# A four-layer graph network on one core: rests of three, two or one edge slots stored as a pair and a single

### Which function is being tuned?

```python
h = relu(layernorm(x)); x = x + cosine attention over edges (softmax of Hn[row].Hn[col], sum of attn * H[col])
h = relu(layernorm(x)); x = x + two GAT convolutions (4 heads of 16, then 1 head of 64)
h = relu(layernorm(x)); x = x + GCN convolution (sum over edges of norm * (h @ W)[src])
# fourth layer, over edges with a type 0..3:
hs, hd = h[src], h[dst]; cat = concat([hd, hs])
gate = sigmoid(cat @ r[etype])
att_feat = leaky_relu(cat @ Wa_w.T + Wa_b); a_sc = sum(att_feat * a[0])
att_n = segment_softmax(a_sc, dst)
h_N = segment_sum(hs * att_n * gate, dst)
x = x + leaky_relu(concat([h, h_N]) @ lin_w.T + lin_b)
```

### What was edited?

Full chunks of a block are now its largest degree divided by 4, rounded down (at least 2; a block of degree 32 or more keeps a full chunk for its rest). The rest of 0 to 3 slots is split: a pair if it is 2 or 3, a single if it is odd. Pairs and singles lie in tables of their own, and chunk n of the short pass joins pair n with single n: three slots of two blocks. The short pass updates two `state` rows for each chunk, with a softmax maximum of its own for each, and in the relation pass loads three rows of `own` for a chunk and not one. ScalarE writes the pairs and singles in the first 49 turns of the cosine pass (three DMAs for each block); SyncE no longer writes the short chunks, writes one block between its two list loads and the others behind them, and takes three destination blocks for a turn and not two. In the relation pass the sum of the gathered and the node's own part (`feat`) is made by two matmuls with the identity into PSUM instead of one VectorE addition, in both the full and the short pass.

```diff
-SHORT = 2
-SHORT_AT = CHUNKS
+PAIR = 2
+REST = PAIR + 1
 UNUSED_AT = BLOCKS + 16
-TABLE = SHORT_AT + UNUSED_AT + BLOCKS
+PAIRS_AT = CHUNKS
+ONES_AT = PAIRS_AT + UNUSED_AT + BLOCKS
+TABLE = ONES_AT + UNUSED_AT + BLOCKS
...
-PAIRS_OF = BLOCKS // WRITTEN
+DST_EACH = 3
+DST_FIRST = BLOCKS % DST_EACH
+DST_TURNS = BLOCKS // DST_EACH
+REST_EACH = 2
+REST_TURNS = BLOCKS // REST_EACH
+LEAST_TURNS = REST_TURNS + 1
...
-PARTS = (Part(SLOTS, 0, 0, CHUNKS // RING - 2, True), Part(SHORT, SHORT_AT, 5, -(-BLOCKS // RING), False))
+PARTS = (Part(SLOTS, 0, 0, CHUNKS // RING - 2, True), Part(REST, PAIRS_AT, 5, -(-BLOCKS // RING), False))
...
+                ch.link(ts(nch[:, 2:3], dmax[:, 0:1], float(WIDE), float(SLOTS - 1), ALU.is_ge, ALU.mult))
+                ch.link(tt(nch_i[:, :], dmax[:, 0:1], nch[:, 2:3], ALU.add))
+                ch.link(nc.vector.tensor_single_scalar(nch_i[:, :], nch_i[:, :], 2, ALU.logical_shift_right))
+                ch.link(ts(dmax[:, 1:2], nch_i[:, :], float(LEAST), None, ALU.max))
+                ch.link(ts(nch[:, 0:1], dmax[:, 1:2], float(SLOTS), None, ALU.mult))
+                ch.link(tt(nch[:, 0:1], dmax[:, 0:1], nch[:, 0:1], ALU.subtract))
+                ch.link(ts(nch[:, 0:1], nch[:, 0:1], 0.0, None, ALU.max))
+                ch.link(ts(dmax[:, 2:3], nch[:, 0:1], float(PAIR), None, ALU.is_ge))
+                ch.link(ts(nch[:, 1:2], dmax[:, 2:3], float(PAIR), None, ALU.mult))
+                ch.link(tt(dmax[:, 3:4], nch[:, 0:1], nch[:, 1:2], ALU.subtract))
...
+def write_rest(nc, eng, lists, b, written):
+
+    row_i, tab, rows = lists.row_i, lists.chunk_tab, lists.rows
+    place = eng.value_load(row_i[0:1, 7, bass.ds(b, 1)], min_val=1, max_val=WCH - 1)
+    pair = eng.value_load(row_i[0:1, 6, bass.ds(b, 1)], min_val=PAIRS_AT, max_val=ONES_AT - 1)
+    eng.dma_start(tab[bass.ds(chunk_at(nc, pair), 1)].rearrange("a p c -> p a c"),
+                  rows[:, bass.ds(b, 1), bass.ds(place, 1), 0:lists.crow].rearrange("p a b c -> p (a b) c"))\
+        .then_inc(written, 16)
+    one = eng.value_load(row_i[0:1, 10, bass.ds(b, 1)], min_val=ONES_AT, max_val=TABLE - 1)
+    off = eng.value_load(row_i[0:1, 11, bass.ds(b, 1)], min_val=0, max_val=PAIR)
+    n = lists.one_cols
+    eng.dma_start(tab[bass.ds(chunk_at(nc, one), 1), :, 0:n].rearrange("a p c -> p a c"),
+                  rows[:, bass.ds(b, 1), bass.ds(place, 1), bass.ds(off, n)].rearrange("p a b c -> p (a b) c"),
+                  allow_slow_non_contiguous=True).then_inc(written, 16)
+    eng.dma_start(tab[bass.ds(chunk_at(nc, one), 1), :, n:n + 1].rearrange("a p c -> p a c"),
+                  rows[:, bass.ds(b, 1), 0, lists.crow - 1:lists.crow], allow_slow_non_contiguous=True)\
+        .then_inc(written, 16)
 
 
 def written_before(sp, lists, b, row):
...
+def load_list(sp, part, r, i, tab, columns, s):
+
+    sp.wait_ge(r.list_used[s], (i + 1) * PER_STAGE)
+    sp.sem_inc(r.tick, 1)
+    first = lambda base: bass.ds(i * RING + (base + s * PER_STAGE), PER_STAGE)
+    if r.apart:
+        for to, base, cols in ((r.pairs, PAIRS_AT, r.pair_cols), (r.ones, ONES_AT, r.one_cols)):
+            sp.dma_start(to[s][:, :, :], tab[first(base), :, 0:cols].rearrange("a p c -> p a c"))\
+                .then_inc(r.list_in[s], 16)
+    else:
+        sp.dma_start(r.lists[s][:, :, :], tab[first(part.base), :, 0:columns].rearrange("a p c -> p a c"))\
+            .then_inc(r.list_in[s], 16)
+
+
+def load_meta(sp, lists, part, r, i):
+
+    sp.sem_inc(r.tick, 1)
+    block = lists.crow - 1
+    for j, (base, col) in enumerate(((part.base, block),) if part.whole else ((PAIRS_AT, block), (ONES_AT, lists.one_cols))):
+        sp.dma_start(r.meta[:, j, :], lists.chunk_tab[bass.ds(i * RING + base, RING), 0, col:col + 1]
+                     .rearrange("a c -> c a"), allow_slow_non_contiguous=True).then_inc(r.meta_in, 16)
+
+
...
+                both = sp.value_load(lists.ctl_i[0:1, 7:8], min_val=WRITE_TURNS + 1, max_val=WRITE_TURNS + DST_TURNS - 1)
                 with sp.Fori(0, WRITE_TURNS) as i:
                     b = FIRST + i * WRITTEN
                     sp.wait_ge(src_written, written_before(sp, lists, b, 5) * 16)
-                    sp.sem_inc(r.tick, 1)
-                    load_lists(nc, sp, lists, part, r, i, lists.chunk_tab, r.columns, False)
-                    write_blocks(nc, sp, lists, b, b + WRITTEN, src_written)
+                    load(i, 0)
+                    write_blocks(nc, sp, lists, b, b + 1, src_written)
+                    load(i, 1)
+                    write_blocks(nc, sp, lists, b + 1, b + WRITTEN, src_written)
+                write_blocks(nc, sp, k.at_dst, 0, DST_FIRST, dst_written)
                 sp.wait_ge(src_written, written_before(sp, lists, BLOCKS, 5) * 16)
                 sp.sem_inc(r.tick, 1)
                 with sp.Fori(WRITE_TURNS, both) as i:
-                    load_lists(nc, sp, lists, part, r, i, lists.chunk_tab, r.columns, False)
-                    b = (i - WRITE_TURNS) * WRITTEN
-                    write_blocks(nc, sp, k.at_dst, b, b + WRITTEN, dst_written)
+                    b = (i - WRITE_TURNS) * DST_EACH + DST_FIRST
+                    load(i, 0)
+                    write_blocks(nc, sp, k.at_dst, b, b + 1, dst_written)
+                    load(i, 1)
+                    write_blocks(nc, sp, k.at_dst, b + 1, b + DST_EACH, dst_written)
                 one_block(nc, sp)
                 with sp.Fori(both, n) as i:
-                    load_lists(nc, sp, lists, part, r, i, lists.chunk_tab, r.columns, False)
-                pair = sp.value_load(lists.ctl_i[0:1, 4:5], min_val=1, max_val=PAIRS_OF - 1)
-                with sp.Fori(pair, PAIRS_OF) as j:
...
+                with act.Fori(0, REST_TURNS) as i:
+                    for q in range(RING):
+                        weight(i, q)
+                        write_rest(nc, act, (lists, k.at_dst)[q // REST_EACH], i * REST_EACH + q % REST_EACH, rest_written)
...
+                def top_of(q, rows, blk):
+                    return ts.add(nc.vector.tensor_reduce(flat_row(top, blk),
+                                                          e[:, q % 2, rows, :].rearrange("p s h -> p h s"), AX, ALU.max))
+
+                def less_top(q, rows, n_of, blk):
+                    return nc.vector.tensor_tensor(e[:, q % 2, rows, :], e[:, q % 2, rows, :],
+                                                   bc(top[:, bass.ds(blk, 1), :], [P, n_of, heads]), ALU.subtract)
 
                 def maxima(q, after):
                     ts.wait(after)
-                    return ts.add(nc.vector.tensor_reduce(top[:, bass.ds(b[q], 1), :].rearrange("p b h -> p (b h)"),
-                                                          e[:, q % 2, :, :].rearrange("p s h -> p h s"), AX, ALU.max))
+                    n_a = top_of(q, mine, b[q])
+                    if part.whole:
+                        return n_a
+                    ts.wait(n_a)
+                    ts.add(less_top(q, mine, A + 1, b[q]))
+                    n_b = ts.add(nc.vector.tensor_copy(e[:, q % 2, S + 1, :], flat_row(top, b_one[q])))
+                    ts.wait(n_b)
...
+                    row = lambda blk: state[:, bass.ds(blk, 1), 0:HW].rearrange("p b f -> p (b f)")
+                    n_a = ts.add(nc.vector.tensor_tensor(row(b[q]), chunk_sum[:, :], old[:, :], ALU.add))
+                    if part.whole:
+                        return n_a
+                    ts.wait(n_a)
+                    ts.wait(old_state(q, S + 1, b_one[q]))
+                    return ts.add(nc.vector.tensor_tensor(row(b_one[q]), prod[:, PAIR, :], old[:, :], ALU.add))
...
+        p_feat = [m.ps(f"p_feat{z}", [P, S, D]) for z in range(2)]
...
+                    for j in range(OWNS):
+                        sp.dma_start(own[:, q, j, :], k.own_tab[bass.ds(b[q] if j < A else b_one[q], 1)]
+                                     .rearrange("a p c -> p (a c)")).then_inc(own_in[q], 16)
...
-                def features(q):
-                    z = q % 2
-                    dve.wait_ge(r.landed[q], i * (16 * S) + 16 * S)
-                    dve.wait_ge(own_in[q], i * 16 + 16)
-                    nc.vector.tensor_tensor(feat[:, q, :, :], r.got[:, q, :, 0:D],
-                                            bc(own[:, q, 0:D].unsqueeze(1), [P, S, D]), ALU.add)\
-                        .then_inc(feat_ready, 1)
-
...
-                    nc.scalar.activation(relu[:, q, :, :], feat[:, q, :, :], ACT.Relu).then_inc(relu_ready, 1)
+                    nc.scalar.activation(relu[:, q, :, :], p_feat[q % 2][:, :, :], ACT.Relu).then_inc(relu_ready, 1)
...
+                def features(q):
+                    z = q % 2
+                    pe.wait_ge(r.landed[q], i * (16 * S) + 16 * S)
+                    pe.wait_ge(own_in[q], i * (16 * OWNS) + 16 * OWNS)
+                    pe.wait_ge(relu_ready, i * RING + (q - 1 + FEATS))
```

(122 more changed lines are left out.)

393 lines of the change are left out of this document (204 added, 189 removed).

### Where does the old version spend its time?

How to read it: one execution, slowest core, us unless ns; L and a number is a source line. 1 busy time by engine, 2 the same in 40 slices (tenths; PEclk the granted TensorE clock), 3 DMA queues, 4 the chain that set the end, 5 groups by cost and what they waited for, 6 DMA issues and landing times. The chain is left out here.

```text
span 12392.0 us, 101967 instructions
## 1 busy us (share of the span) xinstructions
PE 1755.4 (14%) x5630; PEld 1128.8 (9%) x5630; DVE 6005.0 (48%) x20460; ACT 1616.5 (13%) x5549; POOL 8725.7 (70%) x8906
## 2 busy tenths in 40 slices
PE   8200000000010000000000000012111033333334
PEld 6200000000000000000000000001100022222223
DVE  9974333333535455454444444222222257777765
ACT  0100000000010000000000000001100034444443
POOL 4475776777567777776777777677777757777765
PEclk9855555555555555555555555555555555555555
DMA  0021344233112222221111111122222134444442
GB/s 20 15 62 12 28 27 26 29 29 28 20 28 34 34 34 34 35 34 26 29 28 29 29 29 29 23 52 65 63 52 50 28 100 108 107 107 107 107 100 62
DMA packets 1008769, 576.30 MB, mean 47 GB/s; under 512 B 758522, under 2 KB 857899, under 8 KB 1008217
## 3 DMA queue, kind: packets, MB, share of 16 engines
q0 software_dynamic: 310656, 410.75, 18.7%
q1 hardware_dynamic: 585123, 100.92, 4.9%
q10 hardware_dynamic: 112816, 63.15, 1.7%
HBM read 487.69 MB, written 86.35 MB: 46 GB/s over the span
## 5 line engine op out<-in xcount | busy, mean ns | idle before, releaser
L1154 POOL DMA_INDIRECT got<-gat_tab,list x3280 | 3121.6, 952 | 1151.7 <-issue 968.9
L1154 POOL DMA_INDIRECT got<-rel_tab,list x1640 | 1645.7, 1003 | 653.1 <-issue 448.5
L1154 POOL DMA_INDIRECT got<-h_tab,list x1640 | 1567.7, 956 | 613.6 <-issue 496.0
L1154 POOL DMA_INDIRECT got<-gcn_tab,list x1640 | 1563.8, 954 | 571.7 <-issue 495.5
L1823 DVE TENSOR_REDUCE chunk_sum<-got 128x64 f32<-128x256 f32 (+1 forms) x436 | 239.7, 550 | 1443.4 <-DMA got<-gcn_tab,list 1311.2
L1251 DVE TENSOR_TENSOR prod<-got,h_all 128x256 f32<-128x256 f32 (+1 forms) x436 | 178.9, 410 | 1275.0 <-DMA got<-h_tab,list 1056.2
L1512 DVE COPY e<-top 128x4 f32 (+1 forms) x872 | 185.2, 212 | 1110.8 <-DMA got<-gat_tab,list 865.7
L2344 PE MATMUL p_gate<-got,ident 128*128 128x256 f32 (+1 forms) x872 | 510.3, 688 | 1384.3 <-DVE gate L2181 1383.7
L1688 ACT ACTIVATE p<-e 128x20 f32<-128x20 f32 (+3 forms) x872 | 185.4, 213 | 3646.1 <-DVE e L1531 3480.9
L1757 PE MATMUL p_t<-ident,hg 128*128 128x128 f32 x98 | 24.6, 428 | 3972.3 <-DVEq L1635 2012.4
L2181 DVE COPY_PREDICATED gate<-is_t,own 128x256 f32<-128x256 int32 (+1 forms) x1308 | 552.2, 422 | 44.9 <-issue 35.2
(11 more groups left out here) (503 smaller groups left out, 8107.9 us busy)
## 6 DMA issues: line engine op xcount, KB each, us to landing
own<-own_tab SPq DMA_DIRECT2D x436, 160.5 KB, 2.4
got<-gat_tab,list POOLq DMA_INDIRECT x3280
rel_tab<-rows ACTq DMA_DIRECT2D x98, 386.0 KB, 2.7
got<-h_tab,list POOLq DMA_INDIRECT x1640
got<-gcn_tab,list POOLq DMA_INDIRECT x1640
got<-rel_tab,list POOLq DMA_INDIRECT x1640
own_tab<-own ACTq DMA_DIRECT2D x98, 160.5 KB, 3.2
chunks_dst<-rows_dst SPq DMA_DIRECT2D x480, 4.5 KB
```

What stands on the lines that cost most here:

```text
L1154: pool.indirect_dma_start(r.got[:, q, j, :], None, table, at(r.lists[s][:, c, j:j + 1]))\
```

### How long did it take before?

| what | before |
|---|---|
| median of 3 runs | 12394.74 us |
| the profiled execution | 12393.72 us, span 12392.0 us |
| GpSimd (POOL) busy | 8725.7 us, 70% |
| VectorE (DVE) busy | 6005.0 us, 48% |
| TensorE (PE), ScalarE (ACT) busy | 1755.4 us, 1616.5 us |
| gathers | 8200, which is 5 passes of 1640 |
| TensorE's granted clock in the passes | 0.50 of full speed |

### What happened to the run time?

Run time went down by 3.1%.

The changed kernel took 12016.33 us (median of 4 runs, 12011.98 to 12020.89) against 12397.78 us before: ratio 0.9693, 95% interval 0.9676 to 0.971, 381 us less.

A forecast was written before the change was run, and what follows sets the result against it. The prediction took GpSimd, issuing one gather after another, to bound the edge passes. It summed 285 us saved, 95 added and 100 won back to about 290 less: 12110 us, range 12010 to 12220.

The forecast's parts named there:

- Time follows the number of gathers: All five edge passes: GpSimd's gathers set the time; 1596 a pass for 1640, 220 fewer at 1.30 us, about 285 us saved.
- Three-slot chunks of two blocks: Short passes: more small VectorE operations and list waits add 25 us in GAT 1, 15 in GAT 2, 40 in relation.
- the 145 us of the prediction: Short pass of GAT 1 before the change: time taken for its 104 gathers, with VectorE busy for 91 us.
- the charge of 40 us: Relation pass: cost expected of the three-slot short chunks with their triple loads of own rows, 40 us.
- Earlier list loads: Cosine pass: loading lists earlier wins back about half of the 117 us that GpSimd waits for lists.
- The TensorE sums: Relation pass: feature sum moved off VectorE, 0.43 us a chunk; only the excess over 1.30 us a gather returns, some 40 us.
- the fixed 0.94 us for the gather itself: Edge passes: the gather instruction takes 0.94 us, with about 0.3 us of issue ahead of it.
- the floor of 1.30: Relation pass: GpSimd bounds it, so only its excess over 1.30 us a gather can come back.
- the 0.7 assumed: Relation pass: each of the two added matmuls takes about 0.7 us and fits in a mostly waiting TensorE.
- Strongest way to the other side: Cosine pass writes delay lists and weights in 49 turns, two-block chunks run at 8 us: over 350 us, about 12460; slower 0.05.
- the 95 charged: Added costs: 25 us GAT 1, 15 GAT 2, 40 relation pass, 15 for more index arithmetic and small writes.

### Why was the prediction right, and where its sizes were off?

**The main cause of the measured outcome, 381 us less, is that a pass issues 1600 gathers and not 1640, 200 fewer in all.** GpSimd issues them one behind the other at about 1.30 us. With the split of the rests alone, feature sums on VectorE and both list loads ahead of the writes, the kernel took 12227.49 us against 12426.03, 198.5 us less, and that is net of the list waits, some 60 us, that its small writes brought. Putting a rest of three into a full chunk again, with all else as changed, made 1692 gathers a pass, and the kernel took 12722.44 us. Beside a kernel of the same session with 1600 gathers, its GCN pass took 119.0 us more for the 92 gathers, 1.29 us each. The other two parts gave the rest: loading lists between the writes 103.7 us, the sums on TensorE 67.0 us, each against a kernel of the same session that differs in that part alone.

Point by point:

- *Time follows the number of gathers; about 44 fewer a pass, 285 us.* Right in kind. The count was 1600 and not 1596 (91 full turns and 12 short ones, not 90 and 13), so 40 fewer and 260 us.
- *Three-slot chunks of two blocks charge 25 us in GAT 1, 15 in GAT 2 and 40 in the relation pass, as VectorE comes close to its limit.* Too much. From its first gather to its last the short pass of GAT 1 went from 138.5 us for 104 gathers (the 145 us of the prediction was the width of the window) to 205.7 for 144: 15 us more than 40 gathers at 1.30 us. The two GAT passes together stayed 22 us behind the count. The trace shows list waits there (53.9 us before the gathers, 33.9 before the change), and VectorE busy for 139 of 220 us. In the relation pass the short part took 177.9 us for 104 gathers before and 217.6 for 144 after, 1.71 and 1.51 us each. With the sum still on VectorE and the same three loads of own rows it took 235, 5 us more than the count. So the charge of 40 us was a cost of about 5.
- *Earlier list loads win back half of 117 us in the cosine pass.* The net gain of the pass beside its count was 70 us and not 59, but that it came so near is luck: it hides two larger terms. With both loads first and the split kept, GpSimd's wait for source lists was 161.5 us, and 14.6 in the short part, and not 117. When ScalarE's three small writes for each block were moved to the second half of the pass, 60 us of this wait left the first half and 67 came up in the second. So these writes, left out of this term, cost about 60 us of list waits. The order of the loads took away 104 us (87 with the writes moved late).
- *The TensorE sums give back only the excess over 1.30 us a gather, 40 us.* The part brought 67.0 us. The step that failed is the fixed 0.94 us for the gather itself, and with it the floor of 1.30: the full chunks of the relation pass went from 1.315 us a gather to 1.278. In two kernels of one session that differ in the sum alone, the mean gather of this pass was 1006 ns with it on VectorE and 974 with it on TensorE, at equal count: 51 us. Another 32 us came from buffers freed earlier (waits of 12.8 us and not 44.8) and 19 from lists, while 27 us of issue time were added. That is 75 us in the traces, of which about 5 come with the longer execution that one of them shows. The two matmuls took 0.56 and 0.53 us, below the 0.7 assumed. TensorE's granted clock rose with the same edit, so no run tells how much of the earlier freed buffers is due to it.
- *Strongest way to the other side: small writes on ScalarE's queue hold up lists.* This way exists and was priced too high at over 350 us together with slow short chunks: it cost about 60 us, and the new order of the loads, worth 104 us, more than paid for it.

By the passes, the sum goes so: 25 us too much was expected of the count, about 70 us of the 95 charged did not appear (22 us over the count in the GAT passes, none in the relation pass, 1 us ahead of the cosine pass), and the cosine, relation and GCN passes won 144 us beside their count and not 100. That is about 90 us in all, by which the time came below the forecast of 12110 us, and nearly the whole way to the end of the range.

What stays open: why the gather's own instruction gets shorter when VectorE drops one addition of two tiles in SBUF. The Trainium skill, in "SBUF — State Buffer", section "Who interferes with whom", says that a `tensor_tensor` on VectorE with both inputs in SBUF contends with the reads of GpSimd from SBUF. The 1007 and 972 ns agree with this, but no run here takes away the reads alone. The Trainium skill infers in the same section that such an operation leaves GpSimd's generation of DMA descriptors alone. No run here tells whether the lengthened part of the gather is its reading of the list. By what path the small writes delay list loads is open too, and so is what the third destination block in a turn costs, as no run undid it.

### What carries over to other kernels?

Where one engine issues a gather for every slot, first count the gathers that fetch nothing useful: 2.4% fewer gathers alone gave 1.6 of the 3.1% gained, and a run with more of them priced one at 1.29 to 1.31 us in the passes behind the cosine pass. Then look at what else that engine waits for. Placing the list loads between a turn's table writes, and not ahead of them all, was worth 104 us here, and bookkeeping writes of 4 to 36 bytes a row, though put on another queue, still cost about 60 us of list waits. A VectorE operation can lengthen each instruction of the GpSimd that sets the pace (974 to 1006 ns here), so moving it to a TensorE with time to spare paid although VectorE was busy for only 1444 of 2046 us in the full chunks of this pass before. And two kernels are best compared in one session: here the kernel before differed by 28 us between two.

### What did the runs show of the hardware that was not expected?

- The duration of an indirect DMA issue on GpSimd depends on VectorE's work: mean 1003, 1007 and 1006 ns in the relation pass of three kernels with the sum on VectorE, 972 ns in the changed kernel and 974 in the four others with it on TensorE. In the cosine pass, whose VectorE work on a full chunk is the same in all of them, it was 956 to 959 ns.
- About 1 MB of small writes on one hardware queue in 1000 us raised the DMA engines' busy share from 0.43 to 0.63, mostly by making the gathers' packets take longer (38.0% to 54.8%), and no more GB/s moved (28 without and 27 with them).
- In the relation pass TensorE's granted clock was 0.50 before, the lower level of 1.2 GHz, with TensorE busy 797 of 2046 us. With the extra matmuls it is busy for 1133 of 1870 us, the mean granted clock is 0.73, which lies between the two levels of 1.2 and 2.4 GHz, and the mean gate matmul on the fetched rows of a full chunk takes 579 ns and not 714. Busy time by engine over the full relation chunks of the changed kernel, the clock third from the end:

```profile
9745.00:11615.00 1870.00, 1132.96 (x2909) 748.48 (x2910) 1273.73 (x4639) 779.36 (x2899) 1416.85 (x1456) 0.73 0.44 110
```
